# How far GpSimd may run ahead in the last mixer, and the order in which a transposed copy is written

## What was changed

In `move_lnw` the element order of both access patterns is changed: before, the walk had `t` outside and `h` inside, so that successive writes were four elements apart in SBUF and the PSUM source was read in order; after, `h` is outside and `t` inside, so that the writes are in order and successive reads are 128 elements apart. The data and its place are the same. In GpSimd's loop, the wait for `ln2_coef` at the groups 7, 11, 15, ..., 31 asked for 1, 2, 3, ..., 7 chunks; now the groups 11, 15, ..., 31 ask for 1, 2, ..., 6.

```diff
+POOL_AHEAD = 11
...
         def move_lnw(e, n):
-            return copy(e, ln_w[:, n % 2].rearrange("w (h t) -> w t h", t=4),
-                        bank(n % 2).rearrange("w (t h) -> w t h", t=4))
+            return copy(e, ln_w[:, n % 2].rearrange("w (h t) -> w h t", t=4),
+                        bank(n % 2).rearrange("w (t h) -> w h t", t=4))
...
             for i in range(G4 + 1):
-                if i >= 7 and i % 4 == 3:
-
-                    pool.wait_ge(S("ln2_coef"), (i - 3) // 4)
+                if i >= POOL_AHEAD and i % 4 == 3:
+
+                    pool.wait_ge(S("ln2_coef"), (i - POOL_AHEAD) // 4 + 1)
```

## The program it belongs to

```python
x = x + conv_mixer(layernorm(x))    # spectral convolutions, attention, two mixer layers
t = x.reshape(4, 32 * 128, 128)
z = (t - t.mean(-1)) / sqrt(t.var(-1) + 1e-5)      # layer norm of each row
Wx = z @ W.T
Wx = (Wx - mean(Wx)) * rsqrt(var(Wx) + 1e-5) * gamma + beta   # over all 16384 rows
y[k] = sigmoid(Wx[k] + y[k - 1] @ V.T)             # a scan along the rows
x = t + y
```

## Where the time went without the edit

| | |
|---|---|
| median of 3 runs | 497.24 us (497.1 to 499.32) |
| the profiled execution's own time | 501.7 us |
| its span | 499.9 us |
| TensorE busy, mean granted clock | 360.9 us (72%), 0.898 |
| VectorE busy | 364.0 us (73%) |
| ScalarE busy | 263.2 us (53%) |
| GpSimd busy | 258.3 us (52%) |

### One profiled run, no edit

One profiled execution on the slowest core, in us unless ns is written; L12 is line 12 of the kernel. 1 busy time (PEld: TensorE's weight loads), 2 busy tenths in 40 slices (PEclk: granted clock), 3 DMA queues, 4 the chain that ended last, 5 costly groups with the idle time before them and its releaser, 6 DMA issues.

```text
span 499.9 us, 7077 instructions
## 1 busy us (share of the span) xinstructions
PE 360.9 (72%) x2385; PEld 281.8 (56%) x2385; DVE 364.0 (73%) x954; ACT 263.2 (53%) x530; POOL 258.3 (52%) x292
## 2 busy tenths in 40 slices
PE   0169989998949999899701956667865539697790
PEld 0169958794529998789701834333432227465690
DVE  3589312798967847999799477777778368899790
ACT  0678742520227854555100216888889948598000
POOL 1399940000039949997892567666772299300000
PEclk9989997999968999999955886998799978899796
DMA  8999893987150000035550000000000000000499
GB/s 209 272 305 276 227 304 105 208 314 319 26 207 1 1 1 1 1 112 161 167 155 17 1 0 0 3 0 0 0 2 1 0 1 0 1 2 0 127 286 261
DMA packets 61077, 50.93 MB, mean 102 GB/s; under 512 B 4897, under 2 KB 54481, under 8 KB 60017
## 3 DMA queue, kind: packets, MB, share of 16 engines
q1 hardware_dynamic: 57824, 50.18, 34.5%
q10 hardware_dynamic: 3216, 0.30, 0.6%
HBM read 30.45 MB, written 16.88 MB: 95 GB/s over the span
## 4 chain that ended last, share of the span: by engine, by line
DVE 38%; PE 29%; POOL 14%; ACT 7%; issue 5%; ACTq 3%; DMA 1%; DVEq 0%; SPq 0%
PE PS L625 26%; POOL BIG L571 7%; DVE PS L1475 7%; DVE BIG L1268 4%; DVE SML L1162 4%; PE PS L629 3%; DVE BIG L1443 3%; POOL BIG L611 2%; ACT BIG L1089 2%; POOL BIG L606 2%; ACT SML L388 2%; ACTq L970 2%; DVE SML L1457 2%; DVE BIG L1526 2%; DMA BIG<-xn_rows 1%
## 5 line engine op out<-in xcount | busy, mean ns | idle before, releaser
L625 PE MATMUL PS<-CST,BIG 128*128 128x128 f32 (+6 forms) x994 | 128.9, 322 | 23.4 <-ACT BIG L984 10.3
L625 PEld LDWEIGHTS PS<-CST,BIG 128*128 128x128 f32 (+1 forms) x994 | 114.1, 201 | 42.1 <-issue 12.8
L629 PE MATMUL PS<-CST,BIG 128*128 128x128 f32 (+1 forms) x326 | 54.5, 315 | 62.9 <-DVE BIG L1415 25.4
L629 PEld LDWEIGHTS PS<-CST,BIG 128*128 128x128 f32 (+1 forms) x326 | 44.2, 190 | 85.3 <-issue 54.7
L584 POOL COPY BIG<-BIG 128x512 f32<-128x512 f32 x24 | 30.5, 1324 | 77.6 <-DMA BIG<-xn_rows 74.5
L625 PE MATMUL PS<-BIG 128*128 128x128 f32 (+2 forms) x450 | 55.8, 375 | 2.6 <-DVE BIG L1268 2.1
L1162 DVE BATCH_NORM_STATS2 SML<-BIG 128x6 f32<-128x128 f32 x256 | 53.4, 279 | 5.7 <-DMA BIG<-in_x 4.4
L606 POOL TENSOR_TENSOR BIG<-BIG,SML 128x512 f32<-128x512 f32 x32 | 33.3, 1040 | 42.9 <-DVE SML L1182 27.9
L625 PE MATMUL PS<-BIG,SML 128*128 128x256 f32 (+3 forms) x214 | 48.4, 436 | 5.8 <-ACT BIG L1110 5.8
L388 ACT ACTIVATE BIG<-PS 128x512 f32<-128x512 f32 (+3 forms) x59 | 33.1, 572 | 34.2 <-PE PS L625 26.7
L625 PEld LDWEIGHTS PS<-BIG 128*128 128x128 f32 (+2 forms) x450 | 42.8, 175 | 13.2 <-issue 8.4
(11 more groups left out here) (210 smaller groups left out, 541.6 us busy)
## 6 DMA issues: line engine op xcount, KB each, us to landing
xn_rows<-BIG SPq DMA_DIRECT2D x8, 1024.0 KB, 7.4
BIG<-xn_rows SPq DMA_DIRECT2D x8, 1024.0 KB, 8.0
BIG<-in_x SPq DMA_DIRECT2D x32, 256.0 KB, 3.0
out_x<-BIG SPq DMA_DIRECT2D x32, 256.0 KB, 3.6
BIG<-wy_rows SPq DMA_DIRECT2D x16, 192.0 KB, 5.4
BIG<-BIG SPq DMA_DIRECT2D x16, 192.0 KB, 4.0
BIG<-in_L_conv_mixer_w SPq DMA_DIRECT2D x2, 544.0 KB, 6.4
CST<-in_const SPq DMA_DIRECT2D x1, 547.5 KB, 8.8
```

The costliest lines, as they stand in the source:

```text
L625: return pe.matmul(o, l, rhs, start=start, stop=stop, **k)
L629: return pe.matmul(o, i, ident[0:n, 0:n], is_transpose=True, start=True, stop=True)
```

## Measured

Run time stayed within half a per cent, down by 0.41%.

With both edits the kernel takes 495.91 us (median of 20 runs, 494.75 to 498.22), against 497.96 us for the kernel before (20 runs). The ratio is 0.9959, with a 95% interval of 0.9941 to 0.9976: faster by 0.4%, or 2 us, where 15 us were forecast. A few executions show a slower state of the chip (504.26 us here, 503.33 and 503.42 us in the experiments); every ratio compares the means of the other runs, so it is not quite the quotient of the medians printed beside it.

What follows compares the result with a forecast made beforehand. It took a loop of two waits between GpSimd and VectorE to close the last mixer's 13 us round. Rounds save 12.6 us, the tail 4, less 1.6 for TensorE's clock: 497.2 less 15.0 is 482.2 us, between 476.5 and 489.5.

Steps and rivals of the forecast that it cites:

- VectorE should no longer wait for GpSimd: Last mixer: GpSimd, four groups further on, removes VectorE's wait of about 2.5 us a round, 13.0 to 10.5 us.
- I add 0.7 us: Last mixer, each round: 0.7 us added because GpSimd now runs beside VectorE's small steps for the moments.
- 12.6 were forecast: Last mixer: seven rounds, each going from 13.0 to about 11.2 us, save 12.6 us.
- the forecast 11.2: Last mixer: a round of four groups goes from 13.0 to about 11.2 us with both edits.
- the loop of two waits: Closes the 13 us round: GpSimd waits up to 4.1 us for VectorE's coefficients, then VectorE about 2.5 us for GpSimd's groups.
- its strongest rival: VectorE's small steps wait for GpSimd's instructions: four held 1.0 us each, round 14.5 us, total 503 us; chance of slower 0.03.
- The forecast 482.2 us: Whole kernel with both edits: 497.2 less 15.0 us, expected between 476.5 and 489.5.
- The copies fall from 1062 to about 597 ns: ScalarE's strided-write copies in the last mixer shorten; four a round save 1.86 us, bringing ScalarE to 9.6 us.
- Ten copies in the tail: Tail, where ScalarE is busy 12.47 of 13 us: about ten copies save 0.46 us each, 4 us counted.
- 1.6 us off for TensorE's clock: 1.6 us taken off the 16.6 us gain because TensorE's clock may fall when it works more densely.

## Looking back

### Why the prediction of 15 us was wrong

A round is here the time from one chunk's coefficients of the layer norm to the next chunk's; the first chunk is what comes before. The main cause of the measured outcome: the edit that lets GpSimd run ahead gained nothing, since VectorE's small steps were held while GpSimd ran, and only the new order of ScalarE's copy made the kernel faster, by 2 us. With the copy's order alone the kernel took 495.94 us (ratio 0.9959 to before); with both edits 495.87 in the same comparison; with the run-ahead alone, in an earlier comparison, 499.76, slower than before (ratio 1.0067, interval 1.0018 to 1.0116). With both edits, but GpSimd's pause moved onto VectorE's small steps, it took 482.38 (ratio 0.9735).

- **"VectorE should no longer wait for GpSimd": right.** The wait (10.1 us in four rounds) is gone after the change.
- **"I add 0.7 us" for VectorE's small steps, a round: the step that failed.** In a late round the two first steps of the moments took 1.08 and 1.29 us in place of 0.22 and 0.18. That is about 2.0 us of the 2.5 that the wait gave; VectorE was then busy for 12.7 of 13 us, and the round went from 13.0 to 12.8 us and not to 11.2. For the first chunk the sum had no term at all: there one step was held for 6.67 us, because GpSimd no longer had a pause there, and the chunk took 15.1 us in place of 8.7. The sixth round, where GpSimd had already finished its groups, took 10.1 us in place of 13.0 and shows what was to be had. The seven rounds together saved 6.3 us, where 12.6 were forecast, and the first chunk lost 6.5, so that the chunks took 0.2 us more than before. When GpSimd paused while VectorE did the small steps, they took 0.2 us and a round 10.9, close to the forecast 11.2: the loop of two waits was right, and the mis-sized term was this one. The prediction named the mechanism as its strongest rival (small steps held for 1.0 us each, 503 us), and gave it 3 in 100; the kernel with the run-ahead alone did come out slower.
- **The forecast 482.2 us and the 482.38 us with the pause moved: near each other in part by luck.** In that kernel's trace the seven rounds saved 13.7 us where 12.6 were forecast, the first chunk lost 0.5, the tail gave 1.4 where 4 were counted, and nothing was lost to the clock where 1.6 were taken off.
- **The copies fall from 1062 to about 597 ns: right.** They took 578 ns.
- **Ten copies in the tail, "of which I count 4" us: too much.** From the last coefficients, those of the eighth chunk, to ScalarE's last layer norm 1.4 us were saved (1.7 with the copy's order alone); the last copies behind it are not on the path. There GpSimd begins a run of 32 additions, 31.9 us long before and after, and VectorE's copy of the scan's start states, which the second sweep needs, does not end before that run does. The first sweep arrived 3.1 us earlier, counted from the mixer's start (131.9 in place of 135.0 us), but the copy then took 5.26 us in place of 3.35. With a break in GpSimd's run the copy took 0.29 us and the kernel 490.16 us. The prediction followed the tail along ScalarE and did not see that the path leaves it.
- **1.6 us off for TensorE's clock, for working more densely: not seen in the rounds.** With the pause on the small steps the densest rounds ran at a granted clock of 1.00, beside 0.74 in a round of the kernel before. The fall that was looked at, at the start of the second sweep, came behind idle time: 0.50 after 5.8 us without work.

The Trainium skill's page "SBUF — State Buffer", section "Who interferes with whom", says that a VectorE instruction with two SBUF inputs, or a copy in a two-port mode, cannot run beside a GpSimd instruction that reads SBUF, and that the later one is blocked. The trace agrees on who is held: the moments' steps and the start states' copy read SBUF alone and were, while VectorE's addition of the spectral part, with one input in PSUM, took 675 ns under GpSimd's instructions and 672 with GpSimd idle. Whether the copy ran in a two-port mode, no run here shows. The page says that the first of the two keeps the port "for the whole instruction", by which a held one would be expected in at the next boundary between two instructions of the other engine; here one VectorE step outlasted six GpSimd instructions and one copy the last six of a run, and there the measurement decides.

### What to carry to other kernels

Before a wait of GpSimd is moved or taken away, look at which VectorE instructions run in that pause: small ones with all operands in SBUF may need it. In this kernel it paid to put the pause where those instructions are, one under each of their chains (482.38 us against 495.91 with the pause moved without regard to them), and to give GpSimd's long run a break where a VectorE copy on the path falls into it (490.16 us). The two were not run together. A hold shows in the profile as busy time and not as a wait: look for instructions whose greatest duration is many times their median, and for an engine whose busy time grew at an equal count of instructions.

### What the runs showed of the hardware that was not expected

- A held VectorE instruction need not get its turn between two GpSimd instructions. Under a run without pauses it stayed held for 6.67 us (and 6.68 us with the run-ahead alone and 6.67 with the break), until the run ended; the start states' copy did so in every profile whose run had no break (3.35 to 5.57 us). In other places it was let in at the end of the GpSimd instruction that was running (1.08 and 1.29 us). What decides between the two was not tried and stays open.
- GpSimd itself was not slowed: its additions took 1038 ns in the last run with a held copy beside it and without one.
- ScalarE's copy of 128 x 512 float32 from PSUM took 1062 ns with writes four elements apart in SBUF, and 578 ns with writes in order and PSUM reads 128 elements apart. The stride on the PSUM side cost nothing that shows: other copies of this size by the same helper take 597 ns. The gain itself was forecast, within 19 ns.
- Behind 5.8 us without work TensorE's granted clock was 0.50 for 3 us, and the second sweep took 31.3 us; behind 0.9 us it stayed at 1.00, and the sweep took 29.6.
